# One-hot buffers, paired evictions and the release of gather slots in a graph layer's edge sums

## The edit

- S has two sets of 8 one-hots, by group; L, R and the Abs results have four sets, one for each quadruple of a turn, in place of two. L moves out of the buffer `xn`.
- Each PSUM bank now holds the counts of two quadruples, opened and closed by one mark and evicted by one instruction of ScalarE.
- ScalarE selects the first two quadruples of a turn before it evicts the last two of the turn before. The Abs of a turn no longer waits for TensorE, only its Relu does.
- `add_sum` for pair n adds the sum of pair n-2 and stands ahead of the one-hots of n.
- The matmul at the end of each group that released its slots to POOL (L1119), with its wait, is gone. VectorE increments `group_used` when it begins the group two behind.
- Semaphores are by quadruple and pair in place of one for each one-hot.

The core of the diff:

```diff
-        S = early.take(GT, P)
+        S = early.take(SETS * GT, P)
+        L = early.take(PER_TURN * UNROLL, P)
...
-        part = [p[:, 0:RCOLS] for p in (psD, psE)]
+        part = [p[:, 0:2 * RCOLS].rearrange("p (i c) -> p i c", i=2) for p in (psD, psE)]
...
-                def select_source(j, pb, f, end):
+                def select_source(q, pb, f, end):
...
-                        act.wait_ge(lr_used[s][0], turn)
-                        nc.scalar.activation(apart[s][:, 0, :], ... ACT.Abs ...).then_inc(abs_ready[s], 1)
-                        act.wait_ge(lr_used[s][1], turn)
-                        nc.scalar.activation(apart[s][:, 1, :], ... ACT.Abs ...).then_inc(abs_ready[s], 1)
-                        act.wait_ge(abs_ready[s], turn * 2)
+                        act.wait_ge(l_ready[q], act.snap(turn * 2))
                         for t in range(UNROLL - 1):
-                            nc.scalar.activation(L[:, s * UNROLL + t, :], ... ACT.Relu ...).then_inc(lr_ready[s][t], 1)
+                            nc.scalar.activation(apart[q][:, t, :], ... ACT.Abs ...).then_inc(abs_ready[q], 1)
+                        for t in range(UNROLL - 1):
+                            act.wait_ge(lr_used[q], act.snap(turn * UNROLL + t))
+                            act.wait_ge(abs_ready[q], act.snap(turn * 2 + t))
+                            nc.scalar.activation(L[:, q * UNROLL + t, :], ... ACT.Relu ...).then_inc(l_ready[q], 1)
...
+                def turn_of(b, j, more):
+                    four = windows_of(act, W + 2, PER_TURN if more else 2, 2)
+                    square(kt)
+                    select_source(*four[0])
+                    root(kt)
+                    select_source(*four[1])
+                    evict(b, 0, b * TURNS + j, j)
+                    if more:
                         select_source(*four[2])
-                        evict(b, 1, W, j)
-                        root(kt)
                         select_source(*four[3])
-                        evict(b, 2, W, j)
-                        evict(b, 3, W, j)
+                    evict(b, 1, b * TURNS + j, j)
...
                 def select_node(s, first, block, lane, end):
                     mine = cols[:, 0, s * GT:(s + 1) * GT]
+                    dve.wait_ge(pair_used, first)
+                    dve.sem_inc(group_used, 1)
                     with dve.Fori(first, end) as n:
+                        dve.reg_alu(again, n - first, 1, ALU.min)
+                        dve.reg_alu(pair_due, dve.snap(again) + n, 0, ALU.max)
+                        dve.wait_ge(pair_used, dve.snap(pair_due))
+                        add_sum(n)
...
                         for t in range(GT):
                             c = s * GT + t
-                            dve.wait_ge(s_used[t], n)
-                            nc.vector.tensor_scalar(S[:, t, :], ...
+                            nc.vector.tensor_scalar(S[:, s % SETS * GT + t, :], ...
-                        add_sum(n, mine)
...
-                pe.sem_inc(group_used, RING)
+                pe.sem_inc(group_used, RING - SETS)
...
                 def sum_group(s, full, first, end):
                     with pe.Fori(first, end) as n:
-                        pe.wait_ge(ps_free, n)
+                        pe.wait_ge(ps_free, pe.snap(n + 1))
                         pe.wait_ge(gathered[s], full)
                         for t in range(GT):
                             pe.wait_ge(s_ready[t], n)
...
-                    pe.wait_ge(ps_free, end)
-                    nc.tensor.matmul(used_mark[0:1, :], zeros[:, 0:1], zeros[:, 0:1], ...).then_inc(group_used, 1)
+                        last.then_inc(pair_used, 1)
...
+                            if q % 2 == 0:
+                                open_pair(q // 2, ...)
+                            sum_window(*four[q])
+                            if q % 2:
+                                close_pair(q // 2)
```

More of the change, by code:

```diff
@@ L34 @@
           (HEAVY - 1, HEAVY, ((0, 8, (2, 2)),), 1))
+KV_STAGES = ((0, HEAVY - 1, 2), (HEAVY - 1, HEAVY, 1))
 ROUNDS_MIX = 2
@@ L40 @@
 UNROLL = 3
+SETS = 2
+assert RING % SETS == 0
 CHUNKP = 98
@@ L221, in graph_layer @@
         edges = big[:, at_dst + ECOLS:early.at].rearrange("p (a c) -> p a c", a=3)
-        cur = early.take(2 * 3 * UNROLL).rearrange("p (s a c) -> p s a c", s=2, a=3)
-        S = early.take(GT, P)
+        cur = early.take(PER_TURN * 3 * UNROLL).rearrange("p (s a c) -> p s a c", s=PER_TURN, a=3)
+        S = early.take(SETS * GT, P)
+        L = early.take(PER_TURN * UNROLL, P)
         cols = early.take(2, RING * GT)
@@ L284, in graph_layer @@
         support = [sup[:, i, :] for i in range(2)] + [sup_s_[:, i * D:(i + 1) * D] for i in range(2)]
-        apart = [v.rearrange("p (u q) -> p u q", q=P)[:, 0:UNROLL, :] for v in (
-            sup[:, :, :].rearrange("p a d -> p (a d)"), xT[:, :, :, :].rearrange("p a k q -> p (a k q)"))]
+        apart = [v.rearrange("p (u q) -> p u q", q=P)[:, i:i + UNROLL - 1, :] for v in (
+            sup[:, :, :].rearrange("p a d -> p (a d)"), xT[:, :, :, :].rearrange("p a k q -> p (a k q)")) for i in (0, 2)]
         GH = GROUPS // 2
@@ L355, in rounds_of, with windows_of @@
                 first += (b1 - b0) * per_block
-        def windows_of(eng, W):
-            words = loaded(eng, wtab[0:1, bass.ds(W * 2, 2 * PER_TURN + 3)])
+        def windows_of(eng, W, n=PER_TURN, q0=0):
+            words = loaded(eng, wtab[0:1, bass.ds(W * 2, 2 * n + 2 * PER_TURN - 1)])
             turns = WINDOWS * ECOLS
             begin = counts_of(eng, "begin", words[0::2], 1, turns)
-            return [(j, begin[j], within(words[2 * j + 1], 0, ECOLS), begin[j + 2]) for j in range(PER_TURN)]
+            return [((q0 + j) % PER_TURN, begin[j], within(words[2 * j + 1], 0, ECOLS), begin[j + PER_TURN]) for j in range(n)]
         def flat(v):
@@ L691, in graph_layer @@
         v2, v2k, ps_free = (sem(n) for n in ("v2", "v2k", "ps_free"))
-        s_ready, s_used = ([sem(f"{n}{t}") for t in range(GT)] for n in ("s_ready", "s_used"))
+        s_ready, pair_used = [sem(f"s_ready{t}") for t in range(GT)], sem("pair_used")
         kv_w, kv_mm, kv_sq, kv_std, kvn_ready, dots_mm = (sem(n) for n in (
@@ L696, in graph_layer @@
         counts, counts_row, tables = (sem(n) for n in ("counts", "counts_row", "tables"))
-        abs_ready, cur_ready = ([sem(f"{n}{s}") for s in range(2)] for n in ("abs_ready", "cur_ready"))
+        abs_ready, cur_ready = ([sem(f"{n}{q}") for q in range(PER_TURN)] for n in ("abs_ready", "cur_ready"))
         next_lanes = sem("next_lanes")
-        lr_ready, lr_used = ([[sem(f"{n}{s}_{t}") for t in range(UNROLL)] for s in range(2)] for n in (
-            "lr_ready", "lr_used"))
+        l_ready, r_ready, lr_used = ([sem(f"{n}{q}") for q in range(PER_TURN)] for n in ("l_ready", "r_ready", "lr_used"))
         evicted, applied, apply_added = (sem(n) for n in ("evicted", "applied", "apply_added"))
@@ L706, in graph_layer, with odd @@
         sup_used = sem("sup_used")
-        part = [p[:, 0:RCOLS] for p in (psD, psE)]
-        mark = [p[:, RCOLS:RCOLS + 1] for p in (psD, psE)]
+        part = [p[:, 0:2 * RCOLS].rearrange("p (i c) -> p i c", i=2) for p in (psD, psE)]
+        mark = [p[:, 2 * RCOLS:2 * RCOLS + 1] for p in (psD, psE)]
+        A_quarters = A.rearrange("p h (i l) -> p i h l", i=PER_TURN)
+        def odd(v):
+            return v - (v >> 1) * 2
         whole = psC[1][:, 0:D]
@@ L809, in select_source @@
-                        act.wait_ge(abs_ready[s], turn * 2)
-                        for t in range(UNROLL - 1):
-                            nc.scalar.activation(L[:, s * UNROLL + t, :], apart[s][:, t, :], ACT.Relu, bias=ones[:, 0:1],
-                                                 scale=-1.0).then_inc(lr_ready[s][t], 1)
-                def evict(b, j, W, place):
+                        act.wait_ge(l_ready[q], act.snap(turn * 2))
+                        for t in range(UNROLL - 1):
+                            nc.scalar.activation(apart[q][:, t, :], iota[:, :], ACT.Abs, bias=nlo[:, bass.ds(c + t, 1)],
+                                                 scale=1.0).then_inc(abs_ready[q], 1)
@@ L817, in evict @@
                                (applied, b + 1))
-                    at = within(act.snap(place * WIDE + j * (TURNS * WIDE)), 0, P - WIDE)
-                    nc.scalar.activation(A[:, :, bass.ds(at, WIDE)], part[j % 2].rearrange("p (h d) -> p h d", d=WIDE),
+                    at = within(act.snap(place * WIDE), 0, TURNS * WIDE - WIDE)
+                    nc.scalar.activation(A_quarters[:, 2 * p:2 * p + 2, :, bass.ds(at, WIDE)],
+                                         part[p].rearrange("p i (h d) -> p i h d", d=WIDE),
@@ L832, in root @@
                                          scale=1.0 / DH).then_inc(kv_std, 1)
[L834 to L842, removed]
+                def turn_of(b, j, more):
+                    W = b * PER_BLOCK + j * PER_TURN
```

(102 more changed lines are left out.)

48 lines of the change are left out of this document (19 added, 29 removed).

## What the kernel has to compute

```python
xn = _layernorm(x)                                       # 6250 nodes x 256
support = xn @ W_neighbor
gathered = support[src] * edge_weight[:, None]           # 200,000 edges, sorted by dst
act_neighbor = segment_sum(gathered, dst, 6250)          # low node numbers have many more edges
x = x + xn @ W_self + act_neighbor + bias + mix(xn)      # mix: k, v normed per head, k^T v, q, w_out
x = x + ffn(_layernorm(x))                               # 8 experts of 1024, top 2
```

## Baseline

| | |
|---|---|
| time, median of 3 runs | 2510.07 us (2508.22 to 2515.38) |
| profiled execution, its time / span | 2505.76 / 2503.9 us |
| PE busy | 2184.4 us (87%) |
| PEld busy | 1793.7 us (72%) |
| DVE busy | 1347.0 us (54%) |
| ACT busy | 811.4 us (32%) |
| POOL busy | 1492.8 us (60%) |
| mean granted TensorE clock | 0.959 of full |

### One profiled run, no edit

The page is one execution under the profiler, slowest core; times in us unless marked ns, Lnnn a source line. Parts: engine busy times, 40 slices in busy tenths (PEclk is TensorE's granted clock), DMA queues, the critical chain, the costliest instruction groups (busy, mean ns, idle before and its releaser), DMA issues. The chain is left out here.

```text
span 2503.9 us, 49772 instructions
## 1 busy us (share of the span) xinstructions
PE 2184.4 (87%) x11706; PEld 1793.7 (72%) x11707; DVE 1347.0 (54%) x3896; ACT 811.4 (32%) x2530; POOL 1492.8 (60%) x1637
## 2 busy tenths in 40 slices
PE   5578788888878888899989988858999999999998
PEld 4455666666656666666666667747999999999998
DVE  6866777647675567567567744766222222222222
ACT  3244434213342234134224300124333333333332
POOL 2266777777776677667777777111455555555554
PEclk8899999999999999999999999658999999999999
DMA  8433333553334433533543476582222222222222
GB/s 276 149 90 96 97 105 105 149 159 108 107 108 143 143 106 114 163 113 111 175 142 112 142 219 176 151 293 78 34 38 36 36 38 34 37 38 34 38 36 33
DMA packets 160174, 272.96 MB, mean 109 GB/s; under 512 B 29900, under 2 KB 115660, under 8 KB 159788
## 3 DMA queue, kind: packets, MB, share of 16 engines
q0 software_dynamic: 78480, 195.05, 29.9%
q1 hardware_dynamic: 81632, 77.16, 9.6%
HBM read 232.65 MB, written 39.45 MB: 109 GB/s over the span
## 5 line engine op out<-in xcount | busy, mean ns | idle before, releaser
L782 POOL DMA_INDIRECT big<-support_d,big x1088 | 1059.2, 974 | 394.6 <-issue 292.0
L1115 PE MATMUL psBB<-big 128*128 128x256 f32 x2176 | 525.9, 395 | 79.1 <-DVE big L945 59.6
L1115 PEld LDWEIGHTS psBB<-big 128*128 128x128 f32 x2176 | 418.8, 196 | 187.8 <-issue 127.8
L1574 POOL DMA_INDIRECT out<-accs,sidx x104 | 239.1, 2299 | 288.7 <-DVE accs L1648 242.6
L945 DVE TENSOR_SCALAR big<-big 128x128 f32<-128x128 f32 x1088 | 300.6, 364 | 50.7 <-PE psBB L1115 35.6
L968 DVE TENSOR_SCALAR R_<-big 128x196 f32<-128x196 f32 x768 | 284.5, 398 | 46.2 <-PE psD L1129 29.6
L1129 PE MATMUL psD<-R_,xn 128*128 128x196 f32 x840 | 176.9, 346 | 43.9 <-ACT xn L811 43.7
L1680 PE MATMUL psBB<-accs 128*128 128x128 f32 x1664 | 196.0, 276 | 0.0
L1680 PE MATMUL psC<-accs 128*128 128x128 f32 x1664 | 194.3, 275 | 0.0
L1680 PEld LDWEIGHTS psBB<-accs 128*128 128x128 f32 x1664 | 191.7, 193 | 0.0
L1680 PEld LDWEIGHTS psC<-accs 128*128 128x128 f32 x1664 | 190.0, 192 | 0.1
(11 more groups left out here) (303 smaller groups left out, 2755.9 us busy)
## 6 DMA issues: line engine op xcount, KB each, us to landing
big<-support_d SPq DMA_DIRECT2D x140, 128.0 KB
big<-support_d,big POOLq DMA_INDIRECT x1088
big<-w POOLq DMA_DIRECT2D x16, 1024.0 KB, 11.8
sup_s_<-support_d SPq DMA_DIRECT2D x105, 128.0 KB, 3.3
big<-xnT_d SPq DMA_DIRECT2D x98, 128.0 KB, 3.4
out<-accs SPq DMA_DIRECT2D x7, 896.0 KB, 4.2
accs<-x POOLq DMA_DIRECT2D x5, 896.0 KB, 11.0
xnT_d<-xT SPq DMA_DIRECT2D x25, 128.0 KB, 1.9
```

The costliest lines, as they stand in the source:

```text
L782: nc.gpsimd.indirect_dma_start(out=G[:, s, t, :], out_offset=None, in_=support_d, in_offset=bass.IndirectOffsetOnAxis(ap=idxs[:, s * GT + ...
L1115: nc.tensor.matmul(psBB[:, bank, 0:D], S[:, t, :], G[:, s, t, :], start=(t == 0), stop=(t == GT - 1)).then_inc(s_used[t], 1)
L1574: nc.gpsimd.indirect_dma_start(out=out, out_offset=bass.IndirectOffsetOnAxis(ap=sidx[:, b.s:b.s + 1], axis=0), in_=y[:, b.s, :], in_offset ...
```

## Expected

The prediction took nearly full POOL to bound the edge work, capping the gain near 100 us. TensorE's savings of 18 + 26 + 35 + 19 made near 100 us; half, about 50 us, was counted, giving 2460 us, range 2420 to 2502.

## Timing with the edit

Run time went up by 1.0%.

The changed kernel takes 2536.32 us in the median (2534.86 to 2539.48), against 2510.57 us for the kernel before in the same comparison: a ratio of 1.0104, interval 1.0091 to 1.0118. It is slower by about 26 us. The profiled execution has a span of 2536.9 us, 33 us more than the 2503.9 us of before; its mean granted TensorE clock is 0.955 (0.959 before). The runs of the kernel before show what such a drop goes with: over 36 of its runs the clock lay between 0.953 and 0.963, and the time fell by about 16 us for each 0.01 more. By that, an estimate, 0.004 goes with some 7 us of the 33.

A forecast was written before the change was run, and what follows sets the result against it.

The forecast's parts named there:

- a second set of selection one-hots: Ahead of the node sums, 250 to 1450 us: one-hots of the next group get a second set, saving perhaps a third of 57.4 us.
- the late release is a lag of one group: At POOL's gathers: POOL gets a group's slots back about one group (10 us) later, since VectorE tells it only then.
- the way to a slower time: Ring of effectively three groups: VectorE releases late, POOL never catches up, five us in some fifteen rounds, 2530 us; slower 0.11.
- TensorE saves near 100 us by marks and waits: TensorE, 250 to 1450 us: group marks 18, quadruple marks 26, quadruples' waits for ScalarE 35, node sums 19 us.
- half of it comes through: Edge work: where POOL is full the saving only empties the ring of gathers, so half counts, about 50 us.
- the 35 forecast: TensorE's quadruples: most of their 52.6 us wait for ScalarE saved, as the Abs now runs ahead of TensorE.
- these two terms: TensorE's quadruples, 250 to 1450 us: half of their marks, about 26 us, and most of their wait for ScalarE, 35 us.
- The group marks, 18 us of the forecast: TensorE, 250 to 1450 us: the group marks and some waiting go, saving 18.5 us.
- POOL, nearly full, caps the gain at about 100 us: Edge work: gathers take 1.26 us each; the stage can shrink by POOL's 84 us wait and about 20 us of lead.

## Review

### Why the prediction was wrong

The prediction was 2460 us, 50 us faster; measured were 2536 us, 26 us slower. The main cause is the order of VectorE's work, which the forecast did not treat as a cost at all: the addition of an older node sum now stands ahead of the next group's one-hots. With the additions put behind the one-hots again (and one group behind instead of two), and nothing else changed, the kernel took 2509.7 us, 27 us less, the time of the kernel before. The second cause is the late release of the gather slots: with both undone the kernel took 2482.3 us, 23 us less than with the order alone undone.

- **That a second set of selection one-hots would save a third of the wait ahead of the node sums, 19 us.** This is the step that failed, and with it the missing term beside it: the additions ahead of the one-hots stood in the sum at nothing. The set removes a wait for a free buffer, but the one-hots were late because VectorE came to them late, not because their buffer was in use: in the kernel before, at no sum that TensorE waited for had VectorE waited for TensorE directly before the one-hots. Now the two additions delay them by 0.79 us and the register work ahead of those by up to 1.07 us. In the stretch that the forecast counts, 250 to 1450 us, the wait of 57.4 us did not fall by 19 but rose to 99.3. In the whole edge work it rose from 79.1 us to 146.8 us; with both parts undone and everything else of the change kept it was 69.0 us. In the mixed rounds the gap before a sum went from 1.48 to 3.04 us. The Trainium skill ("Perfetto Trace Analysis", section "Optimizing Scalar/DVE Operations") says that where VectorE is not saturated but causes bubbles on other engines, breaking up its instructions may let work be completed sooner. This trace agrees about the bubbles: VectorE is 54% busy, and TensorE waited 85.5 us for its one-hots. No run broke instructions up; what helped was their order.

- **That the late release is a lag of one group, which takes nothing from the sum.** It was named as the way to a slower time, at 2530 us, with 5 us in each of fifteen rounds. The mechanism was right, and leaving it out of the sum was not: put alone into the kernel before, it made that kernel 1.64% (41 us) slower, and it cost 23 us in the changed kernel once the order was put back. With the order as in the change it cost only about 8 us, so it is not what took the time to 2536 us. The loss is not spread by rounds, though. POOL starts the gathers of group 3 at 160.8 us instead of 140.5 us, as VectorE has not yet come to the group that frees a slot, and from then on it is a group behind. Over groups 4 to 31 a group's last gather was issued 8.4 us before its sum on average, where it had been 25.5 us; that is 17 us less, more than the 10 us of one group. Then POOL's own rate limits: ten sums started about 2 us after their last gather was issued. And at the end the last sums wait 11 us more.

- **That TensorE saves near 100 us by marks and waits, and that half of it comes through.** The listed wait of the quadruples did go from 52.6 to 15.3 us between 250 and 1450 us, 37 us against the 35 forecast, and the busy time of their marks was halved, from some 52 to 25 us. But the marks overlap other matmuls, and part of the wait came back as short stops ahead of single matmuls. From start to start the quadruples, with marks and waits, took 337.0 us between groups 4 and 124 where they had taken 356.6: 20 us, against the 61 that these two terms gave. The group marks, 18 us of the forecast, went too, but their price was the late release: bringing them back with an early release made the kernel 23 us faster. That half of the saving would come through was a guess and was not borne out: what TensorE saved at the quadruples it lost at the node sums, 23 us in the same stretch, and at the rest, 10 us, most of it keys and values that wait for VectorE.

- **That POOL, nearly full, caps the gain at about 100 us.** POOL's part held: 1.26 us for a gather before and after. The best of the variants, with an early release and the old order, still had POOL waiting 55.7 us for slots, and ran 24 us faster than the kernel before, half of the 50 us forecast. That is what the rest of the change is worth together; its parts were not tried one by one. It did not come from the quadruples alone: between groups 4 and 124 they took 12 us less than in the kernel before, the node sums 21 us less, and all else 13 us more. One part that the list of changes leaves out bears on the node sums: VectorE's reduction for the keys and values (`head_sums`), which waits for ScalarE's squares, moved from ahead of a group's one-hots to behind them. In the kernel before 43 of the 79 us of waits ahead of sums fell at one-hots that stood right behind that reduction; with both parts undone none did. It is the order of VectorE's work again, this time to the good; its worth was not measured alone.

What stays open: the run that put the order back changed two things at once, where the additions stand and how far behind they are. The traces speak for the place, but the distance was not tried alone: no run has the additions two behind and after the one-hots. Nor is it known why the granted clock was lower with the late release.

### What to carry to other kernels

A buffer more helps only against a wait for a buffer. Before adding one, look at what the producer does just ahead of the late work, and let an in-order engine do first what another engine waits for, and its own bookkeeping afterwards. A signal that frees the slots of the busiest producer belongs on the engine that knows first; dropping 0.16 us marks and letting an engine that comes by later say it cost 23 us here, and the late signal alone, with the marks kept, 41 us in the kernel before. Price a mark or a wait from start to start and not by the length of its record: 37 us less of listed wait and half of the marks came to 20 us. When two engines run at nearly the same rate, count the lead between them in time, group by group: it shows a starved ring before the averages do.

### What the runs showed of the hardware

That an engine's wait for its own last matmul is dear was not expected. TensorE waiting for the completion of its last matmul and then incrementing a semaphore showed as gaps of about 0.3 us, and with the early release and the old order the kernel took 2504.2 us with that wait and 2482.3 us with a mark matmul that increments the semaphore itself: 0.68% (17 us) for 136 waits, about 0.13 us each. With the order as in the change the same exchange, there with the last matmul of the sum as the releaser, made 1.10% (28 us), 2553.7 against 2527.3 us. The mark matmul took 0.16 us, and the next matmul started 0.1 us after the mark's start. A matmul that carries the signal is cheaper than a queue that stops for it.

The sums that starved for gathers started 2.1 us after POOL had finished issuing the last gather of 128 KB. The Trainium skill ("DMA: Bandwidth & Descriptors", section "Anatomy of one DMA — SWDGE (gpsimd) path") gives a fixed cost of about 2.0 us for a DMA of this kind, and its fit would make 2.3 us of 128 KB, an estimate by that page. The trace is of that size but does not decide: it has 2.1 us from the end of the last issue and 3.0 us from its start.
